# Expert rows added to the output by the DMA, and places worked out on GpSimd

## The edit

As soon as a batch's `x2` is formed, SyncE's queue stores it to the output. The experts' scatters go to the output rows and add there (`compute_op=ALU.add`); `expert_rows`, its clearing, the load, both additions and the final store are gone. Because the two experts of a token now write the same row, the scatters of one expert wait until those of the one before have landed. The destination needs no choice any more, so it is the token number alone. For batches 0 to 5 ScalarE copies the ranks out of PSUM, and GpSimd works out the slots in nine instructions that VectorE did in seven; for batches 6 and 7 VectorE still does it. The record scatters are laid out anew (`pieces`): batch 5 goes in pieces of five and three, all eight of batch 6 in one piece, and batch 7's after them.

The diff, cut to its core:

```diff
+def pieces(b, g):
+    if b == NB:
+        table = {0: [(3, range(0, 5))], 1: [(3, range(5, 8))]}
+    elif b == NB + 1:
+        table = {0: [(3, range(0, 8))]}
+    else:
+        table = {1: [(3, range(0, 2))], 2: [(3, range(2, 5))], 3: [(3, range(5, 8))]}
+    return [(behind, rows) for behind, rows in table.get(g, []) if b - behind >= 0]
...
# SyncE
+            def sums(b):
+                sp.wait_ge(dve_read, dve_turn("out", b))
+                sp.dma_start(out_v[b], x2_all[:, b, :, :]).then_inc(sum_out, 16)
...
-            for k in range(2):
-                for r in range(2):
-                    sp.wait_ge(y_out[r], 16 * TT * (NE // 2 - (r if k == 0 else 0)))
-                for c in range(NB):
-                    sp.dma_start(f_y[c][:, k, :, :], y_v[c][:, k, :, :]).then_inc(f_in[k][c], 16)
-            sp.wait_ge(done_out, 16 * NB)
+            for r in range(2):
+                sp.wait_ge(y_out[r], 16 * TT * (NE // 2))
+            sp.wait_ge(sum_out, 16 * NB)
...
# ScalarE
+                elif name == "rank":
+                    dst, src = ranks_s[:, :], src[:, 0:(TT + 1) * NE]
+                    need(act, route_done, i)
...
-            for c in range(NB):
-                act.wait_ge(f_done, c + 1)
-                act.dma_start(out_v[c], f_y[c][:, 1, :, :]).then_inc(done_out, 16)
...
# VectorE
-            for c in range(NB):
-                v.wait_ge(f_in[0][c], 16)
-                v.tensor_tensor(f_y[c][:, 0, :, :], x2_all[:, c, :, :], f_y[c][:, 0, :, :], ALU.add).then_inc(f_sum, 1)
-            for c in range(NB):
-                v.wait_ge(f_in[1][c], 16)
-                v.wait_ge(f_sum, c + 1)
-                v.tensor_tensor(f_y[c][:, 1, :, :], f_y[c][:, 0, :, :], f_y[c][:, 1, :, :], ALU.add).then_inc(f_done, 1)
...
# GpSimd
+            def work_out_places(k):
+                def last(n):
+                    pool.wait_ge(places_q, 8 * k + n)
+                end = slot_end[:, :, :].broadcast_to([P, TT, NE])
+                rows = addr[:, 0, :, :]
+                pool.wait_ge(act_read, act_turn("rank", k))
+                pool.tensor_tensor(pos[:, :, :], ranks_s[:, 0:TT * NE].rearrange("p (t e) -> p t e", t=TT),
+                                   taken[:, :, :].broadcast_to([P, TT, NE]), ALU.add).then_inc(places_q, 1)
...
+                pool.tensor_tensor(slot_f[:, :, :, :], half_e[:, :, :, 0:1], half_e[:, :, :, 1:2], ALU.add)\
+                    .then_inc(places_q, 1)
+                last(8)
+                need(pool, rec_out[k % RECS], 16 * 2 * TT * (k // RECS))
+                pool.wait_ge(gates_done, k + 1)
+                pool.tensor_scalar(slot[k % RECS][:, :, :, :], slot_f[:, :, :, :], 1.0, 0.0, ALU.mult, ALU.add)\
+                    .then_inc(route_done, 1)
...
-                if live(b - 3, NB):
-                    dispatch(b - 3, range(2 * g, 2 * g + 2))
+                if live(b - 3, NB - 2) and g == 0:
+                    work_out_places(b - 3)
+                for behind, rows in pieces(b, g):
+                    dispatch(b - behind, rows)
...
             def scatter(e, r):
+                need(pool, y_out[1 - r], 16 * TT * half(e + 1))
                 for n in range(TT):
                     pool.wait_ge(y_done, TT * e + n + 1)
                     pool.indirect_dma_start(
-                        out=y_d, out_offset=bass.IndirectOffsetOnAxis(
+                        out=out_rows, out_offset=bass.IndirectOffsetOnAxis(
                             ap=meta[r][:, n, 1:2].bitcast(U32), axis=0),
-                        in_=y[r][:, n, :], in_offset=None, bounds_check=2 * NTOK - 1,
-                        oob_is_err=False).then_inc(y_out[r], 16)
+                        in_=y[r][:, n, :], in_offset=None, bounds_check=NTOK - 1,
+                        oob_is_err=False, compute_op=ALU.add).then_inc(y_out[r], 16)
```

More of the change, by code:

```diff
@@ L56 @@
     (2, 0, "yT", "act", -1, 0), (2, 2, "hid", "act", -1, 0), (2, 4, "avT", "dve", 0, 0), (2, 6, "hid", "act", -1, 1),
-    (3, 0, "hid", "act", -1, 2), (3, 2, "hid", "act", -1, 3), (3, 4, "avT", "dve", 0, 0), (3, 4, "rank", "dve", -2, 0),
+    (3, 0, "hid", "act", -1, 2), (3, 2, "hid", "act", -1, 3), (3, 4, "avT", "dve", 0, 0), (3, 4, "rank", "act", -2, 0),
     (3, 6, "logT", "act", -1, 0),
@@ L61 @@
 SMALL_APART = [
-    (1, 6, "rank", "dve", -2, 0), (3, 4, "zT", "act", 2, 0), (3, 6, "qv", "act", 2, 0),
+    (1, 6, "rank", "dve", -2, 0), (3, 4, "rank", "dve", -2, 0), (3, 4, "zT", "act", 2, 0), (3, 6, "qv", "act", 2, 0),
 ]
@@ L66 @@
          (2, 0): (8,), (2, 1): (9,), (2, 2): (10,), (2, 3): (11,), (2, 5): (12,), (2, 6): (13,),
-         (3, 0): (14,), (3, 1): (15,), (3, 5): (17, 18), (3, 6): (19, 20), (3, 7): (21,)}
+         (3, 0): (14,), (3, 1): (15,), (3, 2): (16,), (3, 5): (17, 18), (3, 6): (19, 20), (3, 7): (21,)}
 ROUTE_APART = {(0, 3): (2, 3), (0, 5): (4, 5, 6, 7), (0, 6): (8, 9, 10), (0, 7): (11, 12, 13),
@@ L84, in apart @@
 def apart(name, i, part):
-    return (name, i) == ("rank", NB - 2) or name in ("zT", "qv") and part == 0 and i in (0, 1)
+    return name == "rank" and i in (NB - 2, NB - 1) or name in ("zT", "qv") and part == 0 and i in (0, 1)
+def pieces(b, g):
[6 more added lines that the diff above has]
+    return [(behind, rows) for behind, rows in table.get(g, []) if b - behind >= 0]
 def small_uses(G, j):
@@ L98, in small_uses @@
     for at_g, at_j, name, reader, ahead, part in SMALL_APART:
-        if (at_g, at_j) == (g, j) and apart(name, b + ahead, part):
+        last_but_one = (name, at_g) == ("rank", 1)
+        if (at_g, at_j) == (g, j) and apart(name, b + ahead, part) and (name != "rank" or last_but_one == (b == NB)):
             uses.append((name, reader, b + ahead, part))
@@ L148, in build @@
     rec_d = nc.dram_tensor("dispatched_rows", (NE * CAP, REC), F32).ap()
-    y_d = nc.dram_tensor("expert_rows", (2 * NTOK, C), F32).ap()
     x_in = x.rearrange("b (p t) c -> b p t c", t=TT)
     rec_v = rec_d.rearrange("(e p n) r -> e p n r", p=P, n=TT)
-    y_v = y_d.rearrange("(k b p t) c -> b p k t c", k=2, p=P, t=TT)
     out_v = out.rearrange("b (p t) c -> b p t c", t=TT)
+    out_rows = out.rearrange("b t c -> (b t) c")
     with ExitStack() as ctx:
@@ L227, in build @@
         taken = sb("taken", [P, 1, NE])
+        ranks_s = sb("ranks_s", [P, (TT + 1) * NE])
+        half_e = sb("half_e", [P, 2, TT, NE // 2])
         pos = sb("pos", [P, TT, NE])
@@ L234, in build @@
         token = sb("token", [P, 1, TT])
-        later = sb("later", [P, 2, TT])
         blank = sb("blank", [P, 1, TT, REC])
@@ L246, in build @@
         y = [sb(f"y{i}", [P, TT, C]) for i in range(2)]
-        f_y = [probs[:, c // 2, 2 * (c % 2):2 * (c % 2) + 2, :].rearrange("p k (t c) -> p k t c", t=TT)
-               for c in range(NB)]
         ps = ctx.enter_context(nc.psum_tensor("ps", [P, 8, 512], F32))
@@ L263, in build @@
         x0_in, x_rest_in = sem("x0_in"), sem("x_rest_in")
-        rec_blank, y_blank = sem("rec_blank"), sem("y_blank")
+        rec_blank, sum_out = sem("rec_blank"), sem("sum_out")
         rec_out = [sem(f"rec_out{i}") for i in range(RECS)]
@@ L283, in build @@
         st_q, st2_q, inv_q, route_q = sem("st_q"), sem("st2_q"), sem("inv_q"), sem("route_q")
+        gates_done, places_q = sem("gates_done"), sem("places_q")
         def two(name):
@@ L292, in build @@
         y_tile, y_full, y_bias, y_done, meta_done = sem("y_tile"), sem("y_full"), sem("y_bias"), sem("y_done"), sem("meta_done")
-        f_in, done_out = [[sem(f"f_in{k}{c}") for c in range(NB)] for k in range(2)], sem("done_out")
-        f_sum, f_done = sem("f_sum"), sem("f_done")
         def landed(sems, X):
@@ L342, in blanks @@
             def blanks(n):
[L344 to L347, removed]
-                    for k in range(2):
-                        sp.dma_start(y_v[n - NE // 2][:, k, :, :], blank[:, 0, :, 0:C]).then_inc(y_blank, 16)
+                sp.dma_start(rec_d.rearrange("(p e n) r -> p e n r", p=P, n=TT)[:, 2 * n:2 * n + 2, :, :],
+                             blank[:, :, :, :].broadcast_to([P, 2, TT, REC])).then_inc(rec_blank, 16)
+            def sums(b):
+                sp.wait_ge(dve_read, dve_turn("out", b))
+                sp.dma_start(out_v[b], x2_all[:, b, :, :]).then_inc(sum_out, 16)
             for G in range(FIRST, LAST):
@@ L359, in _ @@
                     sp.dma_start(rw2_s[:, :, 0:NE], rw2.rearrange("(c p) e -> p c e", p=P)).then_inc(loaded, 16)
-                if live(G, NE // 2 + NB):
+                if live(G, NE // 2):
                     blanks(G)
-                if live(G - NE // 2 - NB, 2):
-                    r = G - NE // 2 - NB
+                if G % GB == 1 and live(G // GB - 1, NB):
+                    sums(G // GB - 1)
+                if live(G - NE // 2, 2):
+                    r = G - NE // 2
                     sp.dma_start(w1[r][:, :], ew1[r]).then_inc(w1_in[r], 16)
@@ L750, in normalise_last @@
                      .then_inc(y_norm, 1)
-            CHAIN = 20
```

(70 more changed lines are left out.)

## What the kernel has to compute

```python
x2 = x + attention(layernorm(x))                       # 8 x 512 x 128
n = layernorm(x2)
logits = relu(n @ rw1 + rb1) @ rw2 + rb2               # 8 experts
vals, ids = top_k(logits, 2)
probs = softmax(vals)
pos = (how many earlier (token, choice) pairs chose this expert)
keep = pos < 512
disp[ids, pos] = n * keep                              # 8 x 512 x 128
eo = relu(disp @ ew1 + eb1) @ ew2 + eb2                # hidden size 512
y = sum over the two choices of eo[ids, pos] * probs * keep
out = x2 + y
```

## Where the time went without the edit

| | |
|---|---|
| time, median of 3 runs | 560.56 us (558.83 to 560.88) |
| the profiled execution's own time | 559.02 us |
| its span in the profile | 557.3 us |
| PE busy | 483.8 us (87%) |
| DVE busy | 424.6 us (76%) |
| ACT busy | 350.2 us (63%) |
| POOL busy | 312.0 us (56%) |

### Profiler output for the unedited kernel

One profiled execution on the slowest core, in us unless ns is written; L12 is line 12 of the kernel. 1 busy time (PEld: TensorE's weight loads), 2 busy tenths in 40 slices (PEclk: granted clock), 3 DMA queues, 4 the chain that ended last, 5 costly groups with the idle time before them and its releaser, 6 DMA issues.

```text
span 557.3 us, 9764 instructions
## 1 busy us (share of the span) xinstructions
PE 483.8 (87%) x3039; PEld 171.2 (31%) x3039; DVE 424.6 (76%) x1023; ACT 350.2 (63%) x676; POOL 312.0 (56%) x677
## 2 busy tenths in 40 slices
PE   4699999999999999999999999999997601999920
PEld 2132222223322322332232233222223201677720
DVE  3899999988998999999999999989914330344463
ACT  2028888888788888788888887888795200322200
POOL 5966444645365667758775764873451773245540
PEclk9999999999999999999999999999999755999975
DMA  6346444466464536433342534243110002245258
GB/s 204 59 75 139 127 112 99 101 118 134 105 96 99 125 90 111 80 64 67 63 77 46 96 64 77 37 84 58 21 23 2 4 6 59 55 129 152 73 185 301
DMA packets 127915, 50.39 MB, mean 90 GB/s; under 512 B 105961, under 2 KB 120001, under 8 KB 127864
## 3 DMA queue, kind: packets, MB, share of 16 engines
q1 hardware_dynamic: 123064, 44.82, 37.5%
q0 software_dynamic: 3072, 2.52, 1.5%
q10 hardware_dynamic: 1728, 2.43, 1.2%
HBM read 13.64 MB, written 14.78 MB: 51 GB/s over the span
## 4 chain that ended last, share of the span: by engine, by line
PE 76%; POOL 5%; DMA 5%; issue 4%; DVE 4%; ACT 3%; SPq 2%; POOLq 0%; ACTq 0%; DVEq 0%
PE ps L445 21%; PE ps L424 16%; PE ps L435 12%; PE ps L546 5%; PE ps L560 5%; PE ps L489 5%; PE ps L451 4%; POOL dispatched_rows L1139 3%; PE ps L479 3%; ACT probs L612 2%; PE ps L484 2%; PE ps L493 1%; PE ps L498 1%; DMA probs<-expert_rows 1%; DMA x_all<-in_L_attn_x_dram 1%
## 5 line engine op out<-in xcount | busy, mean ns | idle before, releaser
L873 DVE TENSOR_REDUCE neg_max<-ps 128x1 f32<-128x512 f32 x512 | 323.2, 681 | 24.5 <-PE ps L435 22.3
L612 ACT ACTIVATE probs<-ps 128x512 f32<-128x512 f32 x512 | 276.7, 602 | 51.9 <-PE ps L424 50.9
L445 PE MATMUL ps<-probs,va 128*9 128x512 f32 x1024 | 133.9, 595 | 0.2 <-ACT probs L612 0.2
L435 PE MATMUL ps<-ks,qs 64*128 64x512 bf16 x512 | 127.1, 388 | 0.7 <-DVE neg_max L873 0.4
L424 PE MATMUL ps<-qm,ks 64*128 64x512 bf16 x512 | 119.5, 386 | 3.2 <-ACT probs L612 1.2
L424 PEld LDWEIGHTS ps<-qm,ks 64*128 64x128 bf16 x512 | 31.0, 93 | 172.6 <-ACT probs L612 141.0
L1139 POOL DMA_INDIRECT dispatched_rows<-rec,slot x64 | 64.2, 1003 | 29.1 <-issue 27.4
L1075 POOL TENSOR_SCALAR qa<-neg_max 128x16 bf16<-128x16 f32 x32 | 8.4, 263 | 99.8 <-DVE neg_max L873 99.8
L1180 POOL DMA_INDIRECT expert_rows<-y,meta x32 | 31.4, 982 | 40.5 <-DVE y L938 34.7
L435 PEld LDWEIGHTS ps<-ks,qs 64*128 64x128 bf16 x512 | 34.8, 96 | 22.1 <-DVE neg_max L873 15.8
L489 PE MATMUL ps<-yT,rw_s 128*128 128x512 f32 x64 | 37.2, 673 | 0.8 <-ACT yT L643 0.8
(11 more groups left out here) (140 smaller groups left out, 533.9 us busy)
## 6 DMA issues: line engine op xcount, KB each, us to landing
expert_rows<-blank SPq DMA_DIRECT2D x16, 256.0 KB, 2.9
w<-in_L_ffn_ew_dram SPq DMA_DIRECT2D x16, 256.0 KB, 3.2
probs<-expert_rows SPq DMA_DIRECT2D x16, 256.0 KB, 4.4
dispatched_rows<-blank SPq DMA_DIRECT2D x4, 520.0 KB, 3.1
rec_l<-dispatched_rows SPq DMA_DIRECT2D x8, 260.0 KB, 3.9
x_all<-in_L_attn_x_dram SPq DMA_DIRECT2D x8, 256.0 KB, 4.6
out_dram<-probs ACTq DMA_DIRECT2D x8, 256.0 KB, 4.8
dispatched_rows<-rec,slot POOLq DMA_INDIRECT x64, 2.2
```

The lines of the kernel that those rows point to most:

```text
L435: pe.matmul(dve_bank("plain", X, 2 * u + i), qs[X % 2][head, pair, tt * P:(tt + 1) * P], ks[X % 4][head, pair, :], start=True, stop=True). ...
L445: mm = pe.matmul(acc[32 * h:32 * h + D + 1, :], va[G // GB % 3][:, st, HG * (G % GB) + h, :], probs[:, st, h, :], start=(st == 0), stop=(s ...
L612: act.activation(probs[:, st, 2 * pair + i, :], act_bank("exp", G, 2 * j + i), ACT.Exp, scale=SCALE).then_inc(act_read, 1)
L873: v.tensor_reduce(neg_max[X % 2][:, pair, tt, i, :], dve_bank("plain", X, 2 * u + i), AXIS.X, ALU.max, negate=True).then_inc(dve_read, 1)
```

## Forecast, written ahead of the run

Adding scatters, not TensorE, were to pace the experts: first scatter at 479.0 us, seven turns of 8.6 us to 539.2, last four issues and landing to a span of 547.5, 551 us in all; range 541 to 562.

## Timing with the edit

Run time went up by 0.63%.

The changed kernel takes 564.27 us (median of five, 563.53 to 565.2) against 560.48 us for the kernel before: ratio 1.0063, 95% interval 1.0044 to 1.0082. It is slower by 0.6%. The profiled execution has a span of 562.2 us, against 557.3.

A forecast was written before the change was run, and what follows sets the result against it.

The forecast's parts named there:

- the mechanism of the turns: In the experts: four issues 3.83 us, landing 4.5 and wake 0.3 make turns of 8.6 us, over TensorE's 7.45.
- the issue of an adding scatter: In each expert's turn: four issues take 3.83 us, as with plain scatters.
- a landing no slower than now: Case for the experts: turns hide behind TensorE and the time is about 542 us.
- the landing: At each turn's end: an adding scatter lands in 4.5 us, 1.1 above the median of 3.4.
- the wake: In each expert's turn, after the landing: 0.3 us.
- the close of the program: At the kernel's end: the kernel ends when the last scatter has landed, at 547.5 us of span.
- the gain before the experts: Last batch's record scatters: they follow the slot cast at about 452.3 us instead of 456.18, gaining 3.9 us.
- the prediction's first point: In attention, bound by TensorE: moving place arithmetic from VectorE to GpSimd is worth little before about 430 us.
- first expert scatter: At the start of the experts' scatters: it moves from 482.9 to 479.0 us.
- seven turns: From the first expert's scatters to the last expert's: turns of 8.6 us, reaching 539.2 us.
- The gain that was forecast for the end: After the experts: loading expert rows, two additions and the store go; the kernel ends with the last scatter's landing.
- a slow addition: Strongest way to slower, in the landing: gain gone at 5.7 us, time about 571 us at 7 us; slower's chance 0.16.

## Afterwards

### Why the prediction was wrong

The prediction was 551 us, in a range of 541 to 562, with 0.75 on faster; measured were 564.27 us, slower than the 560.48 before.

**The main cause.** With the change, an expert's scatters wait until those of the expert before have landed, because both may add to the same row. A turn goes from an expert's first scatter to the next expert's first. Adding scatters with that wait make a turn of 9.8 us on average (the first scatters of the first and the last expert start at 480.48 and 548.92 us: 68.44 us over seven turns), where TensorE needs 7.45 us for an expert (the turn of the kernel before, whose scatters wait for nothing but their data). All seven turns ended with the landing, for which GpSimd stood idle 18.6 us in all. From the first to the last expert scatter it took 74.0 us instead of 53.9. That both are needed, the adding form and the wait, is shown by runs: with plain scatters behind the same wait (the addition is left out) the kernel took 546.24 us, with adding scatters and no wait (odd experts write to a second tensor and are left out of the output) 547.87, with neither 545.77, with both 564.27. The additions in memory do not set the pace by themselves, and the wait costs next to nothing when a turn just fits under TensorE's time: with plain scatters it took 7.4 us on average. Of the 2.4 us that the adding form puts on such a turn, 1.7 are the four issues (5.56 us from the first to the last instead of 3.84) and 0.7 the landing of the last (3.45 us instead of 2.76, means of seven). The Trainium skill, "DMA: Bandwidth & Descriptors", section "Rules for kernel authors", says that an accumulating DMA reads its destination and writes it later with nothing holding the bytes in between, so that one must wait for the earlier DMA's semaphore; no run here tried the same target without the wait.

**Right: the mechanism of the turns.** The prediction said that the scatters, not TensorE, would set the pace of the experts, as three issue intervals, a landing and a wake (the time from the landing to GpSimd's next scatter), 8.6 us. They did, at 9.8 us.

**Wrong: the issue of an adding scatter, the step that failed.** The prediction took four issues from the rows of the plain scatter, 3.83 us from first to last, and put the price of adding wholly on the landing. Most of it was in the issue. One issue took GpSimd 1.54 us instead of 0.97, so four start over 5.56 us on average: 1.7 us more for each expert and 13.8 over the eight, more than the 9.8 that the whole change was to gain. In the same page of the Trainium skill, section "Anatomy of one DMA — SWDGE (gpsimd) path", the table has it that "You can emit a lot of descriptors before the incremental cost shows up". It gives no figure for scatters that add; here the issue of as many rows took 0.57 us longer when they add, and the measurement decides. For a landing no slower than now the prediction had the turns hide behind TensorE, at 542 us; the medians of the landing were alike (3.3 and 3.4 us), and the turns took 9.8 us all the same.

**Off in the other direction: the landing.** It was put at 4.5 us, and 0.3 for the wake. Measured were 3.3 us as a median for the landing, and 9.78 - 5.56 = 4.2 us for landing and wake together, 0.6 less than assumed: the landing that a turn waited for took 3.45 us on average, the wake 0.77 in every turn. Adding does slow the landing, as the prediction held: with plain scatters behind the same wait landing and wake took 3.5 us on average (2.9 to 4.7). The 3.4 us to which it added 1.1 were too many here.

**Missing: the close of the program.** The prediction let the kernel end when the last scatter landed. It landed at 557.8 us; the span ended at 562.2. In between, GpSimd's DRAIN, the instruction that closes its program, ran until 562.0. In the kernel before it ended at 546.4, behind the loads and stores that run to 557.3, and cost nothing; the change took away what hid it. No run took this close away, so what it does is open; that it comes last is what the records of all four kernels that end in a scatter show (4.1 to 6.6 us after the landing). Without it, by subtraction (564.27 - 4.4 = 559.9 us, an estimate), the change would have come out about even.

**Too large: the gain before the experts.** The last batch's record scatters were to start at 452.3 us, right behind the cast of that batch's slots at 451.81; they started at 453.69, because the cast came 0.6 us later and the first issue 1.3 us after it. The gain was 2.5 us of the forecast 3.9. Where the cast falls differs by more than 0.6 us anyway: 450.84 to 454.08 us in the traces of the five kernels with this half of the change. So no run speaks against the prediction's first point, that moving the arithmetic of the places to GpSimd is worth little in attention. With this half of the change alone the kernel took 558.29 us, ratio 0.9955 (0.9934 to 0.9977).

**The sum, term by term.** The prediction had the first expert scatter at 479.0 us, then seven turns of 8.6, four issues over 3.83 and a landing of 4.5, a span of 547.5; measured were 562.2. The differences: first scatter +1.5; seven turns +8.2 (68.4 against 60.2); the last four issues +1.7; the last landing -1.2; the close +4.4. Together +14.6. The gain that was forecast for the end is real: from the last scatter's start to the end of the program it took 7.7 us instead of 20.5. It was spent on the 20.1 us by which the scatters grew longer.

The prediction named a slow addition as the way to the other side, with a break-even of 5.7 us for the landing. The slow part was mainly the issue, and it did not need much: 1.7 us a turn and an end that was not counted.

### What to carry to other kernels

A transfer that must wait for the one before it costs its whole chain, issue and landing and wake, in every turn; compare that chain with the time of the engine that paces the stage before taking the wait on, and use the duration of the form that will be issued, since an adding scatter took 1.54 us of GpSimd where a plain one took 0.97. Alone, the adding form cost 2.1 us and the wait 0.5 us; together they cost 18.5 us (564.27 - 545.77). When a kernel's last stage is removed, look for what ran hidden behind it.

### What the runs showed of the hardware

An adding scatter of 128 rows of 512 bytes moves no more bytes from GpSimd's queue but many more packets. The queue's line in the page of the kernel before, and then of the changed one (packets, MB, share of 16 engines):

```profile
q0 software_dynamic: 3072, 2.52, 1.5%
```

```profile
q0 software_dynamic: 6656, 2.53, 3.5%
```

That is (6656 - 3072) / 32 = 112 packets more for each of the 32 expert scatters. With plain scatters in the changed kernel it was 3072 again, and the issue 0.97 us; with adding scatters and no wait 6656, and 1.54 us. The longer issue and the packets came and went together in all the runs; which makes which is not shown.

An adding scatter also lands later. Counted from the start of the issue, the last expert's four landed after 3.2 to 3.4 us in both kernels that add, and after 2.2 us in both whose plain scatters go straight to the output and close the kernel.

The wake was the same whatever was scattered: GpSimd's next scatter started 0.77 us after the landing in all seven turns of adding scatters with the wait, and 0.78 us after it in all seven of plain ones.

GpSimd's closing DRAIN ended a steady time after the end of its last scatter's issue: 5.96 us in both kernels whose last scatter adds, 7.92 us in both that end with a plain one, and 8.25 and 8.44 us in the two that load and store after their plain scatters. It was not over when the data had landed.
